# Attention scores in two row tiles of the array side by side

## The chip, the cores and the metric

The kernel runs on one core of a Trainium2 chip. The metric is the device time of one execution in microseconds, the median of several runs. One further execution was taken with the hardware profiler; its rows are shown below. Engines: PE is TensorE (PEld its weight loads), DVE is VectorE, ACT is ScalarE, POOL is GpSimd, SP issues DMAs.

## The reference, cut to what matters

A cross attention over a short context, then a routed feed-forward layer; B = 4, S = 1024, D = 256, 16 heads of 16, 77 keys a batch.

```python
xn = layernorm(x)
q, k, v = xn @ Wq.T + bq, ctx @ Wk.T + bk, ctx @ Wv.T + bv      # 16 heads of 16
scores = einsum('bhqd,bhkd->bhqk', q, k) / sqrt(16)              # 77 keys
p = softmax(where(mask == 0, -1e9, scores))
x = x + (p @ v, heads joined) @ Wo.T + bo
xt = layernorm(x)
top 2 of 8 experts by softmax(xt @ gate.T);  y = sum over the two of x2 * x3
x = x + y + silu(xt @ sw1.T) * (xt @ sw2.T) @ sw3.T
```

## The kernel before, in words

The 4096 tokens are worked on in eight groups of 512, four tiles of 128 queries each. Step s computes the attention of group s, and between its pieces what follows the attention of group s - 1 (output projection, second layer norm, gate, routing) and the queries of group s + 1. After the eight steps come the shared feed-forward part, the routed experts in 72 tiles, and the sums; the change touches nothing there. The order of work is written out by hand for each engine, and the engines meet in semaphores (`Event`): `x_done.wait(eng, s, k)` waits for the k-th signal of step s.

TensorE's order in a full step (`step`, L1484): scores of tile 0; transposes of the attention output of the group before (`attn_T`, L1452); scores of tile 1; its output projection (`out_proj`, L1457); transposes of tile 0's probabilities (`probs_T`, L1412), scores of tile 2, the rest of these transposes, tile 0's product with the values (`probs_V`, L1428), then tile 1's; transposes of the second layer norm (`xn2_T`, L1467); scores of tile 3; part of tile 2's transposes, the gate (`gate_logits`, L1472), transposes of the next group's xn, tile 2's and tile 3's rest mixed with the next group's queries (`q_half`, L1528).

VectorE takes each tile through `softmax` (L993): the maxima over the keys, bank by bank (L1000), and scores minus maximum into `prob` (L1007), in the order maximum 0, maximum 1, subtraction 0, maximum 2, subtractions 1 and 2. `BANK_HEADS` gives the banks six, six and four heads; `s_done` counts the banks that are ready, `sub_done` those that have been read. Between the softmaxes stand the low halves of attnT, x2T and xnT (L923), layer norm statistics (L907), the routing (L1045 to L1097) and the division by the sums (`norm`, L1024 and L1028). ScalarE takes the exponential, copies transposes and high halves out of PSUM (L706, L732), normalises (L713) and copies the gate's result to `lgs` (L737).

The queries of a tile are kept transposed, `qT`: 128 rows are eight heads of 16, `half` 0 or 1 says which eight. The keys are kept in `kbd` as a block diagonal of 128 rows and 8 x 77 = 616 columns for each half, with zeros where a row's head is not the column's. Both are split into a high and a low part, and `PASSES` multiplies three combinations. A helper, `product` (L1354), issues the three matmuls, so that all of them have line L1358. Every matmul is preceded by a load of its weights.

Of the kernel before, what the change touches and what calls it, by code (L numbers as in the profile page):

```python
# [14 lines left out]
P = 128  # L15
B, S, D = 4, 1024, 256
SK = 77
H, DK = 16, 16
# [5 lines left out]
GB_B = S // GT  # L24
TT = GT // P
DC = D // P
IC = I2 // P
HH = H // DC
# [23 lines left out]

HI, LO = 0, 1
PASSES = ((HI, HI), (HI, LO), (LO, HI))


def chunk_head(c):
# [32 lines left out]
def xattn_ffn_kernel(nc, x, ctxT, mask, mask_rows, wq, wk, wv, wo, bq, bk, bv, bo, gate, w13, w2, b13, b2,  # L90
# [7 lines left out]
    with ExitStack() as ctx:  # L98
# [3 lines left out]
        def sem(name):  # L102
            return ctx.enter_context(nc.semaphore(name))

        def event(name, per=1):
            return Event(sem(name), per)
# [8 lines left out]
        def sb1(name, shape, dt=F32):  # L115
            return sb(name, shape, dt, ph1)
# [3 lines left out]
        kbd = sb1("kbd", [P, B, 2, DC, HH * SK], F32R)  # L120
# [41 lines left out]
        qT = sb1("qT", [P, 2, DC, GT], F32R)  # L162
# [82 lines left out]
        def sb3(name, shape, dt=F32):  # L245
# [20 lines left out]
        SB, PTB, PVB, GB = ps[0:3], ps[3:5], ps[5], ps[6:8]  # L266
# [31 lines left out]
        xnT_done, xnT_hi, xnT_lo, q_done, q_hi, q_lo = (event(n, DC) for n in (  # L298
            "xnT_done", "xnT_hi", "xnT_lo", "q_done", "q_hi", "q_lo"))
        s_done, mx_done = event("s_done", 3 * TT), event("mx_done", 3 * TT)  # L300
        sub_done = event("sub_done", 3 * TT)
        exp_done, pv_done, rs_done, norm_done = (event(n, TT) for n in (
            "exp_done", "pv_done", "rs_done", "norm_done"))
# [1043 lines left out]
        def _(pe):  # L1347
# [6 lines left out]
            def product(o, lhsT, rhs, first=True, last=True, **kw):  # L1354


                for n, (a, b) in enumerate(PASSES):
                    ins = nc.tensor.matmul(o, lhsT(a), rhs(b), start=first and n == 0,  # L1358
                                           stop=last and n == len(PASSES) - 1, **kw)
                return ins  # L1360
# [29 lines left out]
            def scores(s, t):  # L1390
                if t == 0:
                    q_lo.wait(pe, s)
                if isinstance(s, int) and s < GB_B * 2 and s % GB_B == 0 and t == 0:
                    pe.wait_ge(s_kbd, 1 if s == 0 else B)
                b = bass.ds(s // GB_B, 1)

                def score(o, half, c0, c1):
                    return product(o, lambda hl: qT[:, hl, half, t * P:(t + 1) * P],
                                   lambda hl: kbd[:, b, hl, half, c0:c1].rearrange("p a n -> p (a n)"))

                if isinstance(s, int) and s == 0 and t == 0:
                    pe.wait_ge(s_vaug, B)
                n0, n1 = 6 * SK, HH * SK
                sub_done.wait(pe, s, 3 * (t - 1))
                score(SB[0][:, 0:n0], 0, 0, n0).then_inc(s_done.sem, 1)
                sub_done.wait(pe, s, 3 * (t - 1) + 1)
                score(SB[1][:, 0:n1 - n0], 0, n0, n1)
                score(SB[1][:, n1 - n0:n0], 1, 0, 2 * n0 - n1).then_inc(s_done.sem, 1)
                sub_done.wait(pe, s, 3 * (t - 1) + 2)
                score(SB[2][:, 0:2 * (n1 - n0)], 1, 2 * n0 - n1, n1).then_inc(s_done.sem, 1)  # L1410

            def probs_T(s, t, parts):  # L1412

# [70 lines left out]
            def step(s, ffn, att, front):  # L1484
                g = s - 1
                if att:
                    scores(s, 0)
# [4 lines left out]
                if att:  # L1492
                    scores(s, 1)
# [4 lines left out]
                if att:  # L1498
                    probs_T(s, 0, (0, 1))
                    scores(s, 2)  # L1500
                    probs_T(s, 0, (2,))
                    probs_V(s, 0)
                    probs_T(s, 1, (0, 1, 2))
                    probs_V(s, 1)
# [240 lines left out]
```

## Time and profile before

| | us |
|---|---|
| median of 3 runs | 681.48 (680.51 to 684.44) |
| profiled execution, its own time | 680.22 |
| its span in the profile | 678.4 |
| the eight attention steps | about 28 to 314 of the span |

The profiled execution is one of its own; what is worked out from its rows is to be set against its 680.22 us. Step 0 starts at 27.8 us of the span, step 1 at 62.7, step 2 at 97.4, step 3 at 131.7, step 4 at 168.4, step 5 at 205.0, step 6 at 242.8, step 7 at 280.6 (first score matmul of each).

### The profile page before, as it was taken

Reading aid. Unit: us, or ns where it says so; the run is one execution under the profiler, and the core shown is the slowest. Engines: PE = TensorE matmul, PEld = TensorE weight load, DVE = VectorE, ACT = ScalarE, POOL = GpSimd, SP = SyncE. Lnnn points to the kernel's source line nnn. Section 1 sums busy time; section 2 is a strip of 40 time slices with the busy share of each in tenths; the row PEclk is TensorE's granted clock in tenths of the full one; section 3 lists DMA queues with packets and bytes.
Section 4 is the critical chain, followed back from the end, with each engine's and each line's share of the span. In section 5 each row is a group of like instructions: output and inputs, shape, how many; then the busy total and the mean of one; then the engine's idle time right before and its main releaser. Section 6 shows DMA issues by size and latency. Waiting matters only on the chain.

```text
span 678.4 us, 13789 instructions
## 1 busy us (share of the span) xinstructions
PE 609.7 (90%) x4016; PEld 540.5 (80%) x4016; DVE 505.4 (75%) x1185; ACT 310.3 (46%) x634; POOL 228.4 (34%) x339
## 2 busy tenths in 40 slices
PE   5699989998999889898849989899999999999995
PEld 3598988887888888797838878788888788878884
DVE  4975878787887888877527767788888788866665
ACT  2144557574664738475643443343434334332231
POOL 3028202616070514352516501444444444430000
PEclk9899999999998989998978989999999999999999
DMA  8001222424242404146756865433333333328984
GB/s 255 29 2 32 71 85 64 157 64 157 63 157 63 141 17 149 41 148 225 273 225 217 309 220 181 142 102 110 96 110 98 95 109 94 109 91 286 318 288 150
DMA packets 58984, 94.00 MB, mean 139 GB/s; under 512 B 5801, under 2 KB 48169, under 8 KB 56617
## 3 DMA queue, kind: packets, MB, share of 16 engines
q1 hardware_dynamic: 50928, 72.68, 33.1%
q0 software_dynamic: 7184, 20.10, 8.1%
q8 instruction: 34, 0.56, 0.3%
q10 hardware_dynamic: 808, 0.42, 0.3%
q14 instruction: 30, 0.24, 0.1%
HBM read 54.22 MB, written 38.96 MB: 137 GB/s over the span
## 4 chain that ended last, share of the span: by engine, by line
PE 44%; DVE 17%; DMA 14%; issue 10%; ACT 8%; POOL 4%; SPq 1%; DVEq 0%; POOLq 0%; ACTq 0%
PE ps L1358 32%; DMA ys_scratch<-ye,yidx 8%; PE ps L1435 5%; PE ps L1424 3%; DMA xs<-xs_scratch 3%; DVE prob L1007 3%; DVE mx L1000 2%; DVE st L907 2%; DMA w_raw<-in_w 2%; DVE attnT L923 2%; ACT xn L713 1%; ACT probT L706 1%; ACT prob L698 1%; PE ps L1632 1%; POOL xs_scratch L623 1%
## 5 line engine op out<-in xcount | busy, mean ns | idle before, releaser
L1358 PE MATMUL ps<-we_sb,xsT 128*128 x432 | 111.8, 394 | 0.0
L679 POOL DMA_INDIRECT ys_scratch<-ye,yidx x72 | 70.6, 980 | 111.6 <-DMA ys_scratch<-ye,yidx 79.8
L1358 PE MATMUL ps<-x2t_sb,sw_sb 128*128 (+1 forms) x384 | 95.7, 400 | 0.0
L1358 PEld LDWEIGHTS ps<-we_sb,xsT 128*128 128x128 f32 x432 | 76.4, 189 | 12.4
L1358 PEld LDWEIGHTS ps<-x2t_sb,sw_sb 128*128 128x128 f32 x384 | 72.1, 194 | 14.1 <-issue 0.3
L1358 PE MATMUL ps<-kbd,qT 128*128 128x308 f32 (+2 forms) x384 | 71.3, 334 | 9.3 <-DVE qT L1161 7.9
L1435 PE MATMUL ps<-vblk,probT 128*128 128x102 f32 x640 | 78.9, 279 | 0.0
L1435 PEld LDWEIGHTS ps<-vblk,probT 128*128 128x128 f32 x640 | 76.5, 195 | 1.7 <-DVE attn L1028 0.2
L870 ACT ACTIVATE hT<-ps 128x256 fp32r<-128x256 f32 x72 | 27.7, 384 | 107.5 <-PE ps L1655 107.5
L706 ACT ACTIVATE probT<-ps 128x512 f32<-128x512 f32 (+1 forms) x96 | 47.3, 520 | 61.7 <-PE ps L1424 60.1
L623 POOL DMA_INDIRECT xs_scratch<-scaled,posi x64 | 65.3, 1020 | 25.1 <-issue 17.1
L1358 PEld LDWEIGHTS ps<-kbd,qT 128*128 128x128 f32 x384 | 58.6, 198 | 16.6 <-DVE qT L1161 8.8
L1358 PE MATMUL ps<-we_sb,hT 128*128 x432 | 69.5, 297 | 0.3 <-DVE hT L1285 0.3
L1279 DVE TENSOR_TENSOR hb<-ps,b_sb 128x512 f32<-128x512 f32 x72 | 49.8, 692 | 25.6 <-PE ps L1358 25.6
L1358 PE MATMUL ps<-sw_sb,gs 128*128 128x256 f32 x384 | 53.9, 292 | 15.8 <-DVE gs L1219 15.8
L1358 PEld LDWEIGHTS ps<-sw_sb,gs 128*128 128x128 f32 x384 | 51.3, 198 | 20.3 <-DVE gs L1219 14.7
L592 POOL TENSOR_SCALAR ve<-mv 128x4 f32<-128x4 f32 x16 | 3.7, 231 | 187.6 <-DVE mv L912 187.5
L1000 DVE TENSOR_REDUCE mx<-ps 128x6 f32<-128x462 f32 (+1 forms) x96 | 53.4, 578 | 5.3 <-PE ps L1358 4.6
L1358 PEld LDWEIGHTS ps<-we_sb,hT 128*128 128x128 f32 x432 | 56.1, 189 | 0.6 <-issue 0.5
L1007 DVE TENSOR_TENSOR prob<-ps,mx 128x462 f32<-128x462 f32 (+1 forms) x96 | 52.6, 576 | 0.0
L1214 DVE TENSOR_TENSOR gf<-ga,ps 128x512 f32<-128x512 f32 x32 | 21.9, 684 | 38.4 <-ACT ga L831 38.4
L1424 PE MATMUL ps<-cst,prob 128*128 128x128 f32 x320 | 46.5, 276 | 4.5 <-ACT prob L698 2.5
(154 smaller groups left out, 1051.0 us busy)
## 6 DMA issues: line engine op xcount, KB each, us to landing
xs<-xs_scratch SPq DMA_DIRECT2D x72, 130.0 KB, 2.1
x2t_scratch<-x2T SPq DMA_DIRECT2D x8, 1024.0 KB
x2t_sb<-x2t_scratch SPq DMA_DIRECT2D x8, 1024.0 KB, 7.6
xa<-in_x SPq DMA_DIRECT2D x8, 512.0 KB, 4.3
xr<-in_x SPq DMA_DIRECT2D x8, 512.0 KB, 4.7
x_scratch<-x SPq DMA_DIRECT2D x8, 512.0 KB, 3.1
x_sb<-x_scratch SPq DMA_DIRECT2D x8, 512.0 KB, 5.2
w_raw<-in_w SPq DMA_DIRECT2D x8, 512.0 KB, 4.3
```

Source lines behind the costliest of these rows:

```text
L623: pool.indirect_dma_start(xs_d, bass.IndirectOffsetOnAxis(posi[:, i:i + 1], 0), scaled[:, i, :], None,).then_inc(scat.sem, 16)
L679: pool.indirect_dma_start(ys_d, bass.IndirectOffsetOnAxis(yidx[:, j:j + 1], 0), ye[:, j, :], None).then_inc(y_out[j].sem, 16)
L706: nc.scalar.activation(probT[:, 4 * j:4 * j + n, :], PTB[(3 * t + j) % 2][:, 0:n * P].rearrange("p (c t) -> p c t", t=P), ACT.Copy).then_i ...
L870: nc.scalar.activation(hT[:, (j + 1) % 2, HI], ps[4 + (j + 1) % 2][:, 0:HID].rearrange("p (c t) -> p c t", t=P), ACT.Copy).then_inc(hT_hi. ...
L907: last = nc.vector.bn_stats(st[:, t, :], src[:, t, :])
L1000: nc.vector.reduce_max(mx[:, h0:h1], SB[j][:, 0:(h1 - h0) * SK].rearrange("p (h k) -> p h k", k=SK), axis=AX).then_inc(mx_done.sem, 1)
L1007: nc.vector.tensor_tensor(pr[:, h0:h1, :], SB[j][:, 0:(h1 - h0) * SK].rearrange("p (h k) -> p h k", k=SK), mx[:, h0:h1].unsqueeze(2).broad ...
L1214: nc.vector.tensor_tensor(gf[:, i % 2, :], ga[:, i % 2, :], ps[2 * (i % 2) + 1][:, :], ALU.mult).then_inc(gf_ok.sem, 1)
L1279: nc.vector.tensor_tensor(hb[:, j, :], ps[2 + j % 2][:, :], b13_sb[:, e, :].rearrange("p a n -> p (a n)"), ALU.add).then_inc(hb_ok.sem, 1)
L1358: ins = nc.tensor.matmul(o, lhsT(a), rhs(b), start=first and n == 0, stop=last and n == len(PASSES) - 1, **kw)
L1424: last = nc.tensor.transpose(PTB[(3 * t + j) % 2][:, (ch % 4) * P:(ch % 4 + 1) * P], prob[:, t % 2, ch * P:(ch + 1) * P], ident)
L1435: last = nc.tensor.matmul(PVB[:, c0:c0 + VN], probT[:, ch, :], vblk[:, b, ch, :].rearrange("p a n -> p (a n)"), start=(ch == 0), stop=(ch ...
```

## The change

Each half of eight heads is cut at row 64 into two row tiles of four heads. A matmul takes 64 rows of `qT` and of `kbd` (rows 0 to 63 or 64 to 127) and only those columns that its four heads own: 308 for four heads, 154 for two. A bank's six heads are then put together from a matmul of four heads and one of two, and the heads get another order (`SLOT_HEADS`), for which the rows of Wq, bq, Wk and bk are permuted ahead of the launch. `side_by_side` issues the matmuls of two row tiles in turn, which write to different banks. A tile has 18 matmuls in place of 12. The wait ahead of a tile's scores changes too: where each bank waited for its own subtraction of the tile before, the whole block now waits for the last of the three (`3 * (t - 1) + 2`). A new event, `low_done`, orders the second use of the third bank. The batch index is a plain number in place of a dynamic slice.

```diff
+HALF_ROWS = P // 2
+SLOT_HEADS = (0, 1, 2, 3, 6, 7, 8, 9, 4, 5, 12, 13, 10, 11, 14, 15)
...
+        low_done = event("low_done", TT)
...
-                b = bass.ds(s // GB_B, 1)
-
-                def score(o, half, c0, c1):
-                    return product(o, lambda hl: qT[:, hl, half, t * P:(t + 1) * P],
-                                   lambda hl: kbd[:, b, hl, half, c0:c1].rearrange("p a n -> p (a n)"))
-
-                if isinstance(s, int) and s == 0 and t == 0:
+                b = s // GB_B
+
+                def score(bank, o0, rows, half, c0, n):
+
+                    r0 = rows * HALF_ROWS
+                    for m, (q, k) in enumerate(PASSES):
+                        yield nc.tensor.matmul(bank[:, o0:o0 + n], qT[r0:r0 + HALF_ROWS, q, half, t * P:(t + 1) * P],
+                                               kbd[r0:r0 + HALF_ROWS, b, k, half, c0:c0 + n],
+                                               start=m == 0, stop=m == len(PASSES) - 1)
+
+                def side_by_side(one, other):
+
+                    for done_one, done_other in zip(one, other):
+                        pass
+                    return done_one, done_other
+
+                if s == 0 and t == 0:
                     pe.wait_ge(s_vaug, B)
-                n0, n1 = 6 * SK, HH * SK
-                sub_done.wait(pe, s, 3 * (t - 1))
-                score(SB[0][:, 0:n0], 0, 0, n0).then_inc(s_done.sem, 1)
-                sub_done.wait(pe, s, 3 * (t - 1) + 1)
-                score(SB[1][:, 0:n1 - n0], 0, n0, n1)
-                score(SB[1][:, n1 - n0:n0], 1, 0, 2 * n0 - n1).then_inc(s_done.sem, 1)
+                n2, n4 = 2 * SK, 4 * SK
                 sub_done.wait(pe, s, 3 * (t - 1) + 2)
-                score(SB[2][:, 0:2 * (n1 - n0)], 1, 2 * n0 - n1, n1).then_inc(s_done.sem, 1)
+                _, done_low = side_by_side(score(SB[0], n4, 0, 1, 0, n2), score(SB[2], n2, 1, 1, n4 + n2, n2))
+                done_low.then_inc(low_done.sem, 1)
+                done_a, _ = side_by_side(score(SB[0], 0, 0, 0, 0, n4), score(SB[1], 0, 1, 0, n4, n4))
+                done_a.then_inc(s_done.sem, 1)
+                low_done.wait(pe, s, t)
+                done_b, done_c = side_by_side(score(SB[1], n4, 1, 1, n4, n2), score(SB[2], 0, 0, 1, n2, n2))
+                done_b.then_inc(s_done.sem, 1)
+                done_c.then_inc(s_done.sem, 1)
...
+    by_slot = np.concatenate([np.arange(h * DK, (h + 1) * DK) for h in SLOT_HEADS])
+    for name in ("Wq", "bq", "Wk", "bk"):
+        a[name] = a[name][by_slot]
```

## Rows read from the trace of the kernel before

**Rows 1.** The page, part 1: busy time, share of span, instructions.

```profile
PE 609.7 (90%) x4016; PEld 540.5 (80%) x4016; DVE 505.4 (75%) x1185; ACT 310.3 (46%) x634; POOL 228.4 (34%) x339
```

**Rows 2.** Busy time by stretch, one step each; first number its length.

```profile
core 0: us, PE busy (x) PEld busy (x) DVE busy (x) ACT busy (x) POOL busy (x), PEclk, DMA share, GB/s
97.40:131.90 34.50, 32.41 (x250) 29.82 (x250) 27.48 (x82) 21.95 (x42) 13.44 (x20) 1.00 0.33 108
...
168.40:204.90 36.50, 32.62 (x249) 29.85 (x249) 30.31 (x83) 21.95 (x42) 13.89 (x20) 1.00 0.31 102
204.90:242.80 37.90, 33.95 (x250) 31.41 (x250) 30.49 (x84) 21.95 (x42) 13.88 (x20) 0.95 0.29 98
242.80:280.60 37.80, 33.90 (x249) 31.26 (x249) 30.34 (x83) 21.95 (x42) 13.90 (x20) 0.96 0.25 85
```

**Rows 3.** Order of time, step 3, TensorE: start, length, what, idle before.

```profile
131.69 1.84 PEld L1358 LDWEIGHTS ps<-kbd,qT 128*128 128x128 f32 x12
131.72 2.07 PE L1358 MATMUL ps<-kbd,qT 128*128 128x462 f32 x12
...
133.49 0.94 PEld L1351 LDWEIGHTS ps<-cst,attn 128*128 128x128 f32 x8
133.63 1.03 PE L1351 MATMUL ps<-cst,attn 128*128 128x128 f32 x8
...
134.71 2.38 PE L1358 MATMUL ps<-kbd,qT 128*128 128x462 f32 x12
...
137.22 2.89 PEld L1358 LDWEIGHTS ps<-wo_sb,attnT 128*128 128x128 f32 x24 [0.38 <-DVE attnT L923]
...
140.92 1.85 PEld L1358 LDWEIGHTS ps<-kbd,qT 128*128 128x128 f32 x12
...
142.72 0.28 PEld L1424 LDWEIGHTS ps<-cst,prob 128*128 128x128 f32 x2
...
142.97 2.31 PEld L1435 LDWEIGHTS ps<-vblk,probT 128*128 128x128 f32 x20
...
145.18 0.91 PEld L1424 LDWEIGHTS ps<-cst,prob 128*128 128x128 f32 x8
```

**Rows 4.** Order of time, VectorE: four of step 3, the last of step 4.

```profile
134.96 1.02 DVE L1007 TENSOR_TENSOR prob<-ps,mx 128x462 f32<-128x462 f32 x2
...
135.89 1.28 DVE L923 TENSOR_TENSOR attnT<-ps,attnT 128x512 fp32r<-128x512 f32 x2
...
139.11 1.02 DVE L1007 TENSOR_TENSOR prob<-ps,mx 128x462 f32<-128x462 f32 x2
...
145.49 0.26 DVE L1024 RECIPROCAL rsum<-ps 128x16 f32<-128x16 f32 x1 [2.25 <-PE ps L1435]
...
169.38 1.40 DVE L1000 TENSOR_REDUCE mx<-ps 128x6 f32<-128x462 f32 x2 [0.43 <-PE ps L1358]
```

**Rows 5.** Order of time, step 3: ScalarE's normalise, TensorE's transposes of xn.

```profile
152.90 2.08 ACT L713 ACTIVATE xn<-xa,nm,rs 128x256 f32<-128x256 f32 x4 [0.79 <-POOL nm L597]
...
156.18 1.06 PE L1351 MATMUL ps<-cst,xn 128*128 128x128 f32 x8 [0.64 <-ACT lgs L737]
```

**Rows 6.** Two of five lulls of TensorE; posM by its line (ns min/median/max).

```profile
168.38 2.07 PE L1358 MATMUL ps<-kbd,qT 128*128 128x462 f32 x12 [1.85 <-DVE qT L1161]
...
309.77 0.18 PE L1443 MATMUL ps<-sel,tri_b 128*128 128x32 bf16 x1 [1.99 <-DVE sel L1067]
...
L1088 DVE TENSOR_TENSOR posM<-onehot,posA x8: 224/1652/3104, 94.5 to 358.0; 128x64 f32<-128x64 f32 x8
```

**Rows 7.** Granted clock after lulls: busy time by stretch, columns as rows 2.

```profile
168.40:171.80 3.40, 3.34 (x22) 3.02 (x23) 2.81 (x7) 0.87 (x2) 0.00 (x0) 1.00 0.00 0
204.90:208.30 3.40, 3.34 (x12) 3.19 (x13) 1.66 (x5) 0.00 (x0) 0.00 (x0) 0.53 0.00 0
...
310.60:314.00 3.40, 3.40 (x20) 3.40 (x19) 3.05 (x7) 3.31 (x4) 0.00 (x0) 0.55 0.84 351
```

**Rows 8.** Instructions that read kbd: count, ns min/median/max, first and last start.

```profile
L1358 PEld LDWEIGHTS ps<-kbd,qT x384: 186/190/338, 27.8 to 301.4; 128*128 128x128 f32 x192
L1358 PE MATMUL ps<-kbd,qT x384: 234/305/755, 27.8 to 301.5; 128*128 128x308 f32 x96, 128*128 128x462 f32 x64, 128*128 128x154 f32 x32
```

## Prediction

> **What bounds the kernel now.** I read the page first: TensorE is busy for 90% of the span [rows 1]. That average hides that the change touches the eight attention steps alone, so the next view is the busy time by step [rows 2]. One step takes 34.5 to 37.9 us and holds 32 to 34 us of matmul; VectorE has 27 to 31 us in it. Neither leaves the other much air, so I followed one step (s = 3) in order of time and asked at each of its four score blocks, one for each tile t of 128 queries, who waits for whom.
>
> A score block is twelve weight loads and matmuls. From its first load to the first load of what follows it takes 133.49 - 131.69 = 1.80 us, and the same again in tile 2 (142.72 - 140.92) [rows 3]. Between the blocks the reader should see three things. In tile 1 the block is stretched to 2.38 us, since each of its banks waits for VectorE to have subtracted tile 0's maxima there, and the output projection behind it starts at 137.22, right when VectorE has the last of attnT ready (135.89 + 1.28 = 137.17) [rows 3, 4]. In tile 2 it is VectorE that waits: the reciprocal of tile 0's sums starts after 2.25 us of idling for TensorE [rows 4], so what TensorE saves there arrives. In tile 3 ScalarE sets the pace: from the normalise at 152.90 it copies probT and lgs without a pause, and TensorE stands 0.64 us for lgs before it transposes xn at 156.18 [rows 5].
>
> **What one pair of load and matmul costs.** From start to start: 20 pairs of 102 columns take 145.18 - 142.97 = 2.21 us, 0.11 us each, which is no longer the columns' price but the load's; 24 loads ahead of 256 columns take 2.89 us, so (2.89 - 0.19) / 23 = 0.117 us a pair with 0.19 us for the last load [rows 3, 8]. At one column a cycle of the 2.4 GHz level 308 columns are 0.128 us and 462 are 0.193. With 0.11 us for each of the three pairs of 154 columns, the block's 1.80 us closes if every longer pair has 0.014 us on top: 0.142 us for 308 columns, 0.206 us for 462 (3 x 0.206 + 3 x 0.11 + 6 x 0.142 = 1.80).
>
> **The change, part by part.** It removes 12 pairs a tile and adds 18: in each of two row tiles six of 154 columns and three of 308. The columns through one row tile fall from 3696 to 1848, the loads rise by half. VectorE's six instructions a tile, the banks they read and everything on ScalarE and GpSimd are the same; the heads' new order is made ahead of the launch. The wait for low_done asks for matmuls with six pairs between, and costs nothing.
>
> No matmul of 64 rows is in the trace, so the block's new length has bounds only. If the two row tiles load and stream beside each other, a block is 3 x (0.11 + 0.142 + 0.11) = 1.09 us. If the loads queue up one behind the other, it is 18 x 0.11 = 1.98 us; if loads hide but no two matmuls run together, 12 x 0.11 + 6 x 0.142 = 2.17 us. I take 1.09 us, as two tiles use different partitions of qT and kbd and different banks, and keep both ends.
>
> Tile 0: the first bank is ready after the pairs of 154 and of 308 columns, 3 x (0.11 + 0.142) = 0.76 us, where it was 3 x 0.206 = 0.62. VectorE's first maximum is already tied to that moment (it starts 1.00 us after the block in step 4, having waited 0.43 us [rows 4]), so it is 0.14 us later. The transposes of attn come 0.71 us earlier, but what they feed on VectorE stands behind the softmax of tile 0: no gain.
>
> Tile 1: this block now waits for all three subtractions of tile 0. The last ends at 134.96 + 1.02 = 135.98, and 0.14 us later by the above; with 0.04 us for the signal the block would end its 1.09 us at 137.25, and attnT is ready at 137.31 [rows 4]. The output projection thus slips by the same 0.14 us and no more. What is queued on TensorE behind the wait is that projection and all that follows; it needs attnT anyway.
>
> Tile 2: the subtraction it waits for is over at 139.11 + 1.02 = 140.13, before TensorE arrives at 140.92 [rows 3, 4]. The block is 0.71 us shorter. VectorE is idle for 2.25 us there, so the reciprocal, the softmax of tile 2, the statistics of the next group, GpSimd's scale and ScalarE's normalise all move up by 0.71 us.
>
> Tile 3: the 0.71 us is spent in a longer wait for lgs. If ScalarE gave that cover up, the gain would double.
>
> Sum: +0.14 - 0.71 = -0.57 us a step, and eight steps give -4.6 us. Steps 0 and 7 are priced like the rest.
>
> **What the new wait does to the clock.** The transposes of attn end at 133.63 + 1.03 - 0.71 = 133.95 and the block of tile 1 starts at 135.98 + 0.14 + 0.04 = 136.16 [rows 3, 4]: a lull of TensorE of 2.2 us in every step, where the block of tile 1 started 0.05 us after the transposes. The trace has lulls of nearly that length already: in four steps TensorE waits 1.85 to 1.88 us ahead of tile 0, as VectorE's posM takes up to 3.10 us where its shortest took 0.22, and once 1.99 us in step 7 [rows 6]. After three of these five the granted clock fell to 0.52 to 0.55, to the 1.2 GHz level, over the 3.4 us shown; after the others it stayed at 1.00 [rows 7]. The steps with such a fall are 37.9 and 37.8 us long, those with the lull alone 36.5 [rows 2], so a fall costs 1.35 us. With three in five, eight new lulls give between four and five falls, 4.5 x 1.35 = +6.1 us. Bounds: none (0) and all eight (+10.8).
>
> **Changing between array shapes.** At the borders of today's blocks nothing stops: the load for the transposes starts at 133.49, and the score matmuls ahead of it end at 131.72 + 2.07 = 133.79 [rows 3]. I take 0 for a border of 128-row and 64-row matmuls. The upper bound is that the array empties and the next load lies bare, 0.2 us each for the tail of a matmul beyond its columns (their shortest took 0.234 us, of which 154 columns are 0.064) and 0.19 us for a load [rows 8], 0.4 us in all. On the path are the way into tile 0 where no lull precedes it (three steps), the way out of tile 1, and both borders of tile 2: 3 + 3 x 8 = 27 borders, so 0.2 us each would be +5.4 us and 0.4 us +10.8.
>
> The Trainium skill ("TensorEngine Tiling (Array Packing)", Key Properties) says that a change of the tiling mode drains TensorE, while separate tiles may load weights and multiply in parallel. By its second half a block would be the 1.09 us above; by its first the borders cost what the last rival below gives. No row here shows such a border or two tiles.
>
> **The forecast.** 680.22 - 4.6 + 6.1 = 681.7 us in the profiled execution. The median of the runs is 681.48, 1.3 us above it, so 683.0 us: no change that can be told from noise (0.5%, 3.4 us, is about what a measurement here resolves). Its own range, none to eight falls, is 677 to 688. Chance 0.35.
>
> **The rivals.**
> The clock holds. The lull alone costs nothing; -4.6 us gives 677. For it: after two of five such lulls the clock stayed up. Against it: the lulls are a little longer and there are eight. It decides when at most one falls (-4.6 + 1.35 is about the 0.5%). Chance 0.20.
>
> The row tiles share the weight path. Then the first bank is ready after 12 x 0.11 = 1.32 us, 0.70 late; the projection starts at 135.98 + 0.70 + 0.04 + 1.98 = 138.70, 1.48 us late in all; tile 2 loses another 0.18. That is 1.66 us a step, +13.3 us: 695. With matmuls one after another instead (then the change does not do what it says), 0.89 for the first bank, 1.86 for the projection, 0.37 in tile 2, +17.8 us: 699. For it: every load in the trace costs 0.11 us, whatever the matmul. Against it: nothing, as no row has two row tiles. Between the ends the sum crosses zero at a block of about 1.4 us (first bank 0.33 later, projection 0.53, tile 2 0.40 shorter). Chance 0.25.
>
> The borders drain. 27 x 0.2 us on top of -4.6 us leaves +0.8, and with the falls +6.9: 688, 682 to 694 over the number of falls. Chance 0.20. For it: a tail and a bare load are there to be laid open, and no row has a border of this kind; against it: today's borders overlap. The drain that the Trainium skill states (page and section above) is this rival.
>
> **How the numbers follow.** Faster by over 0.5%: most of the held clock (0.17) and 0.05 of the forecast with one or no fall, 0.22. Within 0.5%: 0.03, 0.20 of the forecast and 0.07 of the draining borders, 0.30. Slower: 0.10, 0.25 and 0.13, 0.48. From 676 to 697 the range holds the clock that stays up and the shared weight path at its cheaper end; what is left out is the dearer end of that, part of the worst borders, and a gain above 0.8%.
>
> **What would show it.** In the changed kernel: eighteen loads and matmuls a tile whose rows of one row tile overlap the other's in time, and a block of about 1.1 us in tile 2 (near 2.0 would be the shared path). The border of tile 2 to the transposes behind it: a bare gap of 0.2 us or more would be a drain. In tile 1 TensorE should wait some 2.2 us for VectorE's L1007 line, and the granted clock should be near 0.5 after about half of these waits. The wait of the reciprocal for TensorE should shrink from 2.25 to 1.5 us, that for lgs grow from 0.64 to about 1.3. I am wrong if ScalarE's order no longer holds tile 3's saving back, or if posM's long instruction comes and goes with the shifted times, as that is worth 2 us a step.

## The result, and the profile after

The change makes the kernel slower: 699.44 us (median of four runs, 696.84 to 702.93) against 681.00 us (679.27 to 684.44), a ratio of 1.027 (1.021 to 1.033). The prediction said 683 us and at most 697. Ratios, with their 95% intervals, compare only runs of the faster of the two states that the runs fell into, so they can differ a little from the quotient of the medians, which are of all runs. The profiled execution took 702.93 us, with a span of 701.1 us where it was 678.4. Lines of the kernel move by 5: L1363 is `product`, L1406 the scores, L1441 and L1452 the transposes of the probabilities and their product with the values, L1005 and L1012 the softmax on VectorE, L742 the copy of lgs.

The page of the changed kernel: busy time of the engines, and the granted clock in 40 slices of 17.5 us.

```profile
PE 614.5 (88%) x4208; PEld 545.7 (78%) x4208; DVE 505.4 (72%) x1185; ACT 310.7 (44%) x634; POOL 227.0 (32%) x339
...
PEclk9779999999997989999997989999999999999999
```

VectorE has the very same 505.4 us as in [rows 1]. TensorE has 4.8 us more, though its score blocks got shorter. So the first suspicion falls on the clock row, and the next view is busy time by step (length, busy time of each engine with its count, granted clock, DMA share, GB/s): steps 0 to 3 and step 5.

```profile
core 0: us, PE busy (x) PEld busy (x) DVE busy (x) ACT busy (x) POOL busy (x), PEclk, DMA share, GB/s
27.80:68.80 41.00, 36.82 (x272) 34.84 (x272) 24.06 (x53) 14.88 (x24) 16.95 (x17) 0.79 0.05 14
68.80:105.70 36.90, 33.11 (x276) 30.69 (x275) 27.44 (x82) 18.89 (x34) 6.58 (x10) 0.91 0.21 72
105.70:142.15 36.45, 31.52 (x275) 29.14 (x274) 29.54 (x83) 21.95 (x42) 13.96 (x20) 0.95 0.30 103
142.15:179.84 37.69, 33.01 (x273) 30.41 (x274) 29.44 (x83) 21.94 (x42) 13.90 (x20) 0.91 0.29 99
...
217.50:256.80 39.30, 35.79 (x273) 33.14 (x273) 29.58 (x83) 22.06 (x42) 13.91 (x20) 0.83 0.28 95
```

In [rows 2] the undisturbed step had 34.5 us at a clock of 1.00. Now every step stands below 0.96. Step 0 is the worst: 41.0 us, where it ran from 27.8 to 62.7, 34.9 us.

By the start of step 7 the changed kernel is 14.0 us late (294.6 against 280.6), 6.1 of them from step 0; at the first output of the experts it is 15.7 us late (433.2 against 417.5). The rest of the 22.7 us is lost between the first and the last output of the experts, 192.4 us against 185.4. No instruction is changed there, and in the experiments below that stretch took 185.0 to 192.3 us, in no order that follows the edits. The medians differ by 18.4 us.

TensorE in order of time, step 3 of the changed kernel (start, length, idle time before it and what ended it).

```profile
142.15 1.32 PE L1406 MATMUL ps<-kbd,qT 64*128 64x154 f32 x18 [1.11 <-DVE qT L1166]
143.40 1.09 PE L1356 MATMUL ps<-cst,attn 128*128 128x128 f32 x8
146.38 2.15 PE L1406 MATMUL ps<-kbd,qT 64*128 64x154 f32 x18 [1.89 <-DVE prob L1012]
148.46 3.72 PE L1363 MATMUL ps<-wo_sb,attnT 128*128 128x256 f32 x24
...
167.62 1.94 PE L1356 MATMUL ps<-cst,xn 128*128 128x128 f32 x8 [1.05 <-ACT lgs L742]
```

The block of tile 0 takes 1.32 us where [rows 3] had 2.07: the change does what it says. The block of tile 1 waits 1.89 us for VectorE, and then it and the projection behind it run long: 2.15 us for the same 18 matmuls, 3.72 us for a projection that took 3.0 to 3.1. The same again at the end: TensorE waits 1.05 us for lgs (0.64 in [rows 5]), and eight transposes take 1.94 us in place of 1.06. VectorE in the same step:

```profile
143.28 1.19 DVE L1005 TENSOR_REDUCE mx<-ps 128x6 f32<-128x462 f32 x2 [0.57 <-PE ps L1406]
...
145.31 1.01 DVE L1012 TENSOR_TENSOR prob<-ps,mx 128x462 f32<-128x462 f32 x2
...
156.93 0.26 DVE L1029 RECIPROCAL rsum<-ps 128x16 f32<-128x16 f32 x1 [2.09 <-PE ps L1452]
```

The reciprocal, which waited 2.25 us for TensorE in [rows 4], still waits 2.09: what the block of tile 2 saves, the slow projection ahead of it has spent. Granted clock behind these waits (same columns as the steps above), a counterpart to [rows 7]:

```profile
30.80:44.40 13.60, 12.43 (x73) 11.82 (x74) 6.64 (x13) 3.36 (x5) 0.00 (x0) 0.51 0.00 1
...
146.80:150.20 3.40, 3.40 (x24) 3.26 (x23) 2.84 (x7) 1.59 (x3) 0.00 (x0) 0.53 0.00 0
167.20:170.60 3.40, 2.98 (x15) 3.01 (x16) 2.30 (x18) 0.85 (x4) 2.79 (x3) 0.51 0.94 310
218.30:228.50 10.20, 9.44 (x56) 8.76 (x53) 8.02 (x15) 3.22 (x5) 0.00 (x0) 0.50 0.01 2
```

0.50 to 0.53 is the 1.2 GHz level. Such a stretch begins behind the wait of tile 1 in six of the eight steps (all but 2 and 5), and behind the wait for lgs in five of the six steps that have one. In step 5 it began earlier, at 218.3 us, behind a wait for qT ahead of tile 0, and the block of tile 1 (221.85) already ran in it:

```profile
217.51 1.68 PE L1406 MATMUL ps<-kbd,qT 64*128 64x154 f32 x18 [1.87 <-DVE qT L1166]
```

The stretches shown are 3.4 us long in step 3, 13.6 in step 0 and 10.2 in step 5. Added up from 20 to 330 us, the kernel before had 13.7 us at that level, the changed one 64.9; in each, 3.4 us of it stand ahead of step 0. TensorE's waits in 20 to 330 us (total, times, longest):

```profile
PE ps L1406 <- DVE prob L1012: 14.9, 8, 2.8
PE ps L1356 <- ACT lgs L742: 6.7, 6, 1.4
PE ps L1406 <- DVE qT L1166: 6.0, 6, 1.9
```

The first is new. The wait for lgs was 4.5 us in six, and that for qT 7.9 us in five.

### The profile page after: what moved, and what is told of

It is laid out like the page before. It is cut to its first block, busy times and chain, and to the rows that moved or that the text cites. A ratio compares the mean times of both kernels' runs of the same rounds, so it can differ in the third digit from the quotient of the medians.

```text
span 701.1 us, 14173 instructions
## 1 busy us (share of the span) xinstructions
PE 614.5 (88%) x4208; PEld 545.7 (78%) x4208; DVE 505.4 (72%) x1185; ACT 310.7 (44%) x634; POOL 227.0 (32%) x339
## 4 chain that ended last, share of the span: by engine, by line
PE 40%; DMA 19%; DVE 17%; issue 10%; ACT 7%; POOL 4%; SPq 2%; DVEq 1%; POOLq 0%; ACTq 0%
PE ps L1363 22%; DMA ys_scratch<-ye,yidx 8%; PE ps L1452 6%; DMA xs<-xs_scratch 5%; PE ps L1406 5%; PE ps L1441 4%; DVE prob L1012 3%; DVE mx L1005 2%; DVE st L912 2%; DMA w_raw<-in_w 2%; ACT xn L718 1%; PE ps L1356 1%; ACT probT L711 1%; POOL ys_scratch L684 1%; SPq L474 1%
## 5 line engine op out<-in xcount | busy, mean ns | idle before, releaser
L1363 PE MATMUL ps<-we_sb,xsT 128*128 x432 | 112.5, 396 | 0.0
L1363 PE MATMUL ps<-x2t_sb,sw_sb 128*128 (+1 forms) x384 | 95.7, 399 | 1.6 <-DMA x2t_sb<-x2t_scratch 1.6
L1363 PEld LDWEIGHTS ps<-we_sb,xsT 128*128 128x128 f32 x432 | 76.8, 190 | 12.8
L1363 PEld LDWEIGHTS ps<-x2t_sb,sw_sb 128*128 128x128 f32 x384 | 72.1, 194 | 15.7 <-issue 1.8
L1452 PE MATMUL ps<-vblk,probT 128*128 128x102 f32 x640 | 83.9, 289 | 0.0
L1452 PEld LDWEIGHTS ps<-vblk,probT 128*128 128x128 f32 x640 | 82.2, 207 | 1.6 <-DVE attn L1033 0.2
L875 ACT ACTIVATE hT<-ps 128x256 fp32r<-128x256 f32 x72 | 27.7, 384 | 109.3 <-PE ps L1672 109.3
L1363 PE MATMUL ps<-we_sb,hT 128*128 x432 | 70.4, 299 | 0.2 <-DVE hT L1290 0.2
L1363 PE MATMUL ps<-sw_sb,gs 128*128 128x256 f32 x384 | 54.3, 293 | 16.1 <-DVE gs L1224 16.1
L1363 PEld LDWEIGHTS ps<-sw_sb,gs 128*128 128x128 f32 x384 | 51.8, 199 | 20.4 <-DVE gs L1224 14.1
L1406 PE MATMUL ps<-kbd,qT 64*128 64x154 f32 (+1 forms) x576 | 47.5, 312 | 20.9 <-DVE prob L1012 14.9
L1406 PEld LDWEIGHTS ps<-kbd,qT 64*128 64x128 f32 x576 | 42.2, 208 | 26.9 <-DVE prob L1012 16.9
L1363 PEld LDWEIGHTS ps<-we_sb,hT 128*128 128x128 f32 x432 | 56.9, 191 | 0.8 <-issue 0.4
L1005 DVE TENSOR_REDUCE mx<-ps 128x6 f32<-128x462 f32 (+1 forms) x96 | 52.8, 577 | 6.5 <-PE ps L1406 6.5
L1012 DVE TENSOR_TENSOR prob<-ps,mx 128x462 f32<-128x462 f32 (+1 forms) x96 | 52.5, 574 | 0.0
L1441 PE MATMUL ps<-cst,prob 128*128 128x128 f32 x320 | 49.6, 287 | 2.4 <-ACT probT L711 2.0
```

What stands on the lines that cost most here:

```text
L875: nc.scalar.activation(hT[:, (j + 1) % 2, HI], ps[4 + (j + 1) % 2][:, 0:HID].rearrange("p (c t) -> p c t", t=P), ACT.Copy).then_inc(hT_hi. ...
L1005: nc.vector.reduce_max(mx[:, h0:h1], SB[j][:, 0:(h1 - h0) * SK].rearrange("p (h k) -> p h k", k=SK), axis=AX).then_inc(mx_done.sem, 1)
L1012: nc.vector.tensor_tensor(pr[:, h0:h1, :], SB[j][:, 0:(h1 - h0) * SK].rearrange("p (h k) -> p h k", k=SK), mx[:, h0:h1].unsqueeze(2).broad ...
L1406: yield nc.tensor.matmul(bank[:, o0:o0 + n], qT[r0:r0 + HALF_ROWS, q, half, t * P:(t + 1) * P], kbd[r0:r0 + HALF_ROWS, b, k, half, c0:c0 + n],
L1441: last = nc.tensor.transpose(PTB[(3 * t + j) % 2][:, (ch % 4) * P:(ch % 4 + 1) * P], prob[:, t % 2, ch * P:(ch + 1) * P], ident)
L1452: last = nc.tensor.matmul(PVB[:, c0:c0 + VN], probT[:, ch, :], vblk[:, b, ch, :].rearrange("p a n -> p (a n)"), start=(ch == 0), stop=(ch ...
```

## The experiments

The theory after this reading: the row tiles save time in each block, TensorE spends it in waits (tile 1, lgs), and the clock falls behind them. Three rivals: the coarse wait itself is what delays the step (W); matmuls of 64 rows bring the clock down by themselves, lull or none (R); the row tiles don't run side by side. Each comparison has its own runs of the kernel before, on the same chip.

**The wait alone.** The kernel before, 128-row matmuls, with only the three waits made into one.

```diff
-                sub_done.wait(pe, s, 3 * (t - 1))
+                sub_done.wait(pe, s, 3 * (t - 1) + 2)
                 score(SB[0][:, 0:n0], 0, 0, n0).then_inc(s_done.sem, 1)
-                sub_done.wait(pe, s, 3 * (t - 1) + 1)
...
-                sub_done.wait(pe, s, 3 * (t - 1) + 2)
```

> The kernel before (12 matmuls of 128 rows a tile) with the change's wait alone: the whole block waits for the last subtraction of the tile before. Theory C (the clock: the change loses because TensorE's new lulls let the granted clock fall, 19 falls of 3.4 us in the profile after against 4 before, about 1.7 us lost in each): lulls of some 1.3 us in tile 1, shorter than the 1.9 us that the change has, so some falls more than before but far from 19; the wait itself costs (135.98 + 0.04 + 1.80) - 137.22 = 0.6 us a step, 5 us; 684 to 692 us. Theory W (the wait as such costs the whole 18 us): 699 us with the clock as before.

Measured: 688.37 us against 685.42, ratio 1.006 (1.003 to 1.009). Its waits:

```profile
PE ps L1358 <- DVE prob L1007: 11.7, 8, 2.2
```

The wait of tile 1 is there, 2.2 us in step 0 and at most 1.4 us in the others, since the longer block fills the rest. The clock is at half rate for 23.9 us from 20 to 330 us. The wait alone costs 0.6%, so theory W is out; the other 2% come with the rest of the change. One thing here is easily missed: only one fall of the clock stands behind the wait of tile 1 (step 0). Four stand behind the wait for lgs, in steps 1, 3, 4 and 5, though that wait is as long as in the kernel before (0.64 us, 1.27 in step 1), where none followed it. Step 3 of this run:

```profile
161.44 1.62 PE L1351 MATMUL ps<-cst,xn 128*128 128x128 f32 x8 [0.64 <-ACT lgs L737]
```

```profile
161.80:165.20 3.40, 3.40 (x19) 3.40 (x17) 2.56 (x17) 1.67 (x4) 2.49 (x4) 0.50 0.84 288
```

**Eighteen matmuls, all 128 rows.** The changed kernel with the order, the wait and the count of the change, but each matmul over all rows (the rows that come in addition are zero in those columns of kbd).

```diff
-                    r0 = rows * HALF_ROWS
...
-                        yield nc.tensor.matmul(bank[:, o0:o0 + n], qT[r0:r0 + HALF_ROWS, q, half, t * P:(t + 1) * P],
-                                               kbd[r0:r0 + HALF_ROWS, b, k, half, c0:c0 + n],
+                        yield nc.tensor.matmul(bank[:, o0:o0 + n], qT[:, q, half, t * P:(t + 1) * P],
+                                               kbd[:, b, k, half, c0:c0 + n],
```

> The changed kernel with its 18 matmuls a tile taken over all 128 rows (the other half's rows of kbd are zeros in these columns), so nothing runs side by side; order, banks and waits as changed. Block about 2.0 to 2.2 us. By the prediction's sum for matmuls one after another +18 us: 699 us with a clock much as before, as the lulls are 0.9 us shorter; so about the same time as the change for another reason. Theory R expects the clock back at about 0.97. If the time is well above 700 us, the side by side work is worth something even so.

Measured: 708.84 us, ratio 1.041 (1.033 to 1.048), more than the 699 expected. A block of it that no fall of the clock touches, and one of the changed kernel's step 3 above (1.32 us), differ in the rows alone:

```profile
78.42 2.38 PE L1405 MATMUL ps<-kbd,qT 128*128 128x154 f32 x18
```

```profile
L1406 PEld LDWEIGHTS ps<-kbd,qT x576: 182/188/335, 27.8 to 316.0; 64*128 64x128 f32 x192
L1406 PE MATMUL ps<-kbd,qT x576: 228/299/543, 27.8 to 316.1; 64*128 64x154 f32 x128, 64*128 64x308 f32 x64
```

The second fence is the changed kernel by instruction (ns: shortest, median, longest): a single load or matmul takes much what it took in [rows 8]. The block is shorter because two run at a time. The rival of the shared path is out.

The clock falls here too, with all 128 rows: behind the wait of tile 1, 1.7 us long in this kernel, in seven of the eight steps, for 3.4 us each. Step 3:

```profile
147.21 2.20 PE L1405 MATMUL ps<-kbd,qT 128*128 128x154 f32 x9 [1.66 <-DVE prob L1012]
```

```profile
147.50:150.90 3.40, 3.40 (x17) 3.40 (x17) 1.50 (x3) 1.72 (x3) 0.00 (x0) 0.50 0.00 0
```

So a fall behind that wait does not need matmuls of 64 rows. In step 0, where the wait is 2.5 us, none followed it.

**Both lulls filled.** The changed kernel with matmuls of no use (512 columns of Wq into a bank that is free) ahead of the two waits.

```diff
+            def fill(bank, n):
+                for _ in range(n):
+                    nc.tensor.matmul(bank[:, :], wq_sb[:, HI, 0, 0:P], wq_sb[:, HI, :, :].rearrange("p a n -> p (a n)"),
+                                     start=True, stop=True)
...
+                if t == 1:
+                    fill(PTB[0] if s else GB[1], 7 if s else 10)
                 sub_done.wait(pe, s, 3 * (t - 1) + 2)
...
+                        fill(GB[1], 4)
                         lgs_ok.wait(pe, g)
```

> The changed kernel, with matmuls added whose result nobody reads: seven of 512 columns (ten in step 0) between the transposes of attn and the wait in tile 1, and four ahead of the wait for lgs in tile 3. They fill the lulls and end before what is waited for. Theory C: the falls in the attention steps mostly vanish, and the sum of the prediction without falls shows: 674 to 682 us. Theory R (matmuls of 64 rows themselves bring the clock down, lull or not): falls stay, 692 us or more. Theory W: 699 us.

Measured: 670.57 us, ratio 0.982 (0.977 to 0.987), below the 674 to 682 expected; from 26 to 295 us the clock never falls. With the same 64-row matmuls the time goes from 2.7% above the kernel before to 1.8% below it, so these matmuls don't bring the clock down by themselves, and theory R is out. So is theory W once more, as the wait is still there. But this run had another piece of luck: posM took at most 0.28 us in all steps, where it was up to 3.10 us before and after.

**One lull filled at a time.** The same with only the first fill, then with only the second.

```diff
-                        fill(GB[1], 4)
```

> The changed kernel with the added matmuls in tile 1 alone, none ahead of lgs. Theory C with both lulls at fault: the falls after tile 1's wait vanish, those after the wait for lgs stay (seven in the profile after, 1.4 to 1.7 us each): 682 to 692 us, between the change and the kernel with both lulls filled. If only tile 1's lull matters: the same as with both filled.

```diff
-                if t == 1:
-                    fill(PTB[0] if s else GB[1], 7 if s else 10)
```

> The changed kernel with the four added matmuls ahead of lgs alone, nothing in tile 1's lull of 1.9 us. If tile 1's lull lets the clock fall by itself: falls after about half of eight of them, 1.35 to 1.7 us each, and posM short: 675 to 683 us. If it takes both lulls: as with both filled, 670 to 672 us. Theory W (the wait as such): 690 us or more.

Measured: 685.59 us, ratio 1.002 (0.998 to 1.006), and 679.08 us, ratio 0.985 (0.974 to 0.996). These two can't be set against each other: posM took up to 3.10 us in the first and 0.29 us in the second. So posM had to be taken out of the comparison.

**posM.** posM is a small VectorE instruction of the routing, the product of onehot and posA. In step 3 of the kernel before it stands beside GpSimd's addition of bo to xr (L640), 2.36 us long. VectorE's line, then GpSimd's:

```profile
163.67 3.09 DVE L1088 TENSOR_TENSOR posM<-onehot,posA 128x64 f32<-128x64 f32 x1
```

```profile
164.31 2.36 POOL L640 TENSOR_TENSOR xr<-xr,bo_sb 128x1024 f32<-128x1024 f32 x1
```

posM ends 0.09 us after the addition. The Trainium skill ("SBUF — State Buffer", section "SBUF: two separate sides") says that VectorE and GpSimd share a pair of ports which one instruction holds to its end, and which a VectorE operation needs when it has two inputs in SBUF and a GpSimd operation reads SBUF. posM has two such inputs, and its end fits. Its start does not settle it, as posM is recorded 0.64 us before the addition; which of the two held the ports first is not shown here. The next kernel is the kernel before, with the addition issued ahead of the scatters.

```diff
-                if ffn and not (isinstance(g, int) and g == 0):
-                    scatter(g - 1)
                 if att:
...
                                             ALU.add).then_inc(xr_ok.sem, 1)
+                if ffn and not (isinstance(g, int) and g == 0):
+                    scatter(g - 1)
```

> The kernel before with GpSimd's addition of bo to xr moved ahead of the scatters of its step, so that it does not stand beside VectorE's posM any more. If posM's 3 us come from that addition: posM 0.22 us in all steps, the lulls ahead of tile 0 gone, and with them the two falls behind them; 4 x 2 + 2 x 1.35 + up to 2 us in step 7: 668 to 674 us. If not: 680 us.

Measured: 677.40 us against 689.20, ratio 0.986 (0.977 to 0.994), slower than the 668 to 674 expected. posM in step 3:

```profile
164.94 0.22 DVE L1088 TENSOR_TENSOR posM<-onehot,posA 128x64 f32<-128x64 f32 x1
```

It takes 0.22 us in all eight steps, and the waits of tile 0 are gone. Four of the steps 1 to 6 take 34.5 us; in the other two, 35.5 us long, the clock fell behind the wait for lgs, which the expectation had left out. Filling the lull at lgs in the kernel before, with two matmuls and the addition where it was, came out alike, but there posM again escaped the addition (0.295 us at most), so this run doesn't tell the two apart:

```diff
...
+                        fill(GB[1], 2)
                         lgs_ok.wait(pe, g)
```

> The kernel before, with two matmuls of 512 columns added ahead of the wait for lgs, whose result nobody reads: the control for the changed kernel with its lulls filled (670.57 us, where posM was never longer than 0.28 us and no fall lay in steps 0 to 6). If the gain there came from posM's and the clock's luck and not from the row tiles, this kernel has it too: steps of 34.5 us, posM short, falls only at the start and the end, 671 to 675 us. If the row tiles are what gained, it stays at 679 to 686 us. By the sum of the prediction the row tiles are worth 4.6 us at an equal clock.

Measured: 677.28 us, ratio 0.989 (0.980 to 0.997), above the 671 to 675 expected.

**The row tiles with posM out of the way.** The next four runs have the moved addition. The changed kernel with no fill:

> The changed kernel with the addition to xr moved ahead of the scatters and nothing filled. If the loss of the change is the clock's, it stays slower than its like without row tiles (677.4 us measured): falls after the waits for lgs and in tile 1, eight to fifteen of them, 685 to 697 us. If the loss was posM's, it comes down to 675 us.

The changed kernel with both fills, twice:

> The changed kernel with both lulls filled (added matmuls whose result nobody reads) and GpSimd's addition to xr ahead of the scatters. If posM was already short by chance in the kernel with both lulls filled, the same but for step 7, where onehot took 2.97 us: 667 to 671 us, and steady from run to run. It is the candidate for the fastest.

> The changed kernel with both lulls filled and the addition to xr moved, once more, beside its partner with 128 rows: 669 to 675 us, 2 us below the partner; no falls between step 0 and step 7.

The kernel before with two fills at lgs:

> The kernel before (128 rows) with both cures: two matmuls added ahead of lgs (their result is read by nobody) and GpSimd's addition to xr ahead of the scatters. It is the partner of the next kernel: same clock, no row tiles. Steps of 34.4 us without falls; 672 to 677 us. If the row tiles are worth the prediction's 0.57 us a step at an equal clock, this is 4.6 us slower than the next; by the traces of the kernels with filled lulls (34.2 against 34.4 to 34.5 us a step) about 2 us.

Measured: without fill 691.75 us, ratio 1.008 (1.004 to 1.012), 61.4 us at half rate from 20 to 330 us. The kernel before with the same move had a ratio of 0.986, so with posM short in both the change still costs about 2.2%: the loss is not posM's. With both fills 674.01 us, ratio 0.984 (0.975 to 0.992), and 674.67 us, ratio 0.984 (0.980 to 0.988), no fall in the steps. The kernel before with its fills 680.76 us, ratio 0.987 (0.980 to 0.994), with one fall left, in step 0. The first run with both fills and this last one came out above the times expected for them. In the kernel before, the fills add nothing that shows to the moved addition (0.987 and 0.986). But filling the lulls with useless work is worth 17 us to the changed kernel (691.75 to 674.67, same chip). Against the kernel before with its lulls filled, the row tiles show no difference in these runs that is beyond their intervals. The steps resolve it better. Steps 0 and 3 of the changed kernel with fills, then step 3 of the kernel before with fills:

```profile
28.10:62.40 34.30, 32.28 (x285) 29.69 (x284) 23.67 (x53) 14.78 (x24) 15.94 (x16) 1.00 0.05 17
...
130.70:164.80 34.10, 32.57 (x285) 29.39 (x284) 27.51 (x82) 21.97 (x42) 13.91 (x21) 1.00 0.32 110
```

```profile
132.80:167.30 34.50, 33.05 (x255) 30.09 (x253) 27.53 (x82) 21.96 (x42) 14.02 (x21) 1.00 0.32 110
```

At the same clock of 1.00, steps 1 to 6 take 204.85 and 206.70 us together: the row tiles save 0.31 us a step.

**Which lull.** With the moved addition, only the first fill, and only the second:

> The changed kernel with the addition to xr moved and only tile 1's lull filled (added matmuls, result read by nobody); the lull ahead of lgs, 1.0 to 1.4 us, is open. If tile 1's lull is the whole cause, as the prediction had it: 673 to 677 us, no falls in steps 1 to 6. If the wait for lgs has its share: some five falls behind it, 680 to 685 us.

> The changed kernel with the addition to xr moved and only the lull ahead of lgs filled; tile 1's lull of 1.9 us is open. If tile 1's lull brings falls by itself: 680 to 687 us, falls in five or more of the eight steps. If the two only do it together: 673 to 678 us.

Measured: 677.03 us, ratio 0.988 (0.984 to 0.992), and 683.16 us, ratio 0.995 (0.991 to 0.998). From the 1.008 without fill, the fill of tile 1 alone gives 2.0%, that of lgs alone 1.3%, both 2.4%. With tile 1 filled, two falls are left in steps 1 to 6, both behind lgs. With lgs filled, step 0 still has its long stretch and step 2 a fall behind the wait of tile 1; one in step 1 begins among the filling matmuls, with no wait beyond 0.3 us since tile 1's, 19 us earlier. Steps 3 to 7 have none, though the lull of tile 1 is as long as ever: three steps with falls, where five or more were expected. Without fills a fall followed five of eight waits of tile 1 and all six for lgs. So how often the clock falls behind one lull changes with what is done in the other. Of this kernel, step 0 and a piece of step 3, and the block ahead of that piece:

```profile
28.00:69.20 41.20, 37.02 (x274) 35.03 (x274) 24.07 (x53) 14.88 (x24) 17.00 (x17) 0.79 0.04 14
146.50:150.00 3.50, 3.50 (x35) 3.33 (x35) 3.46 (x8) 0.76 (x3) 0.00 (x0) 1.00 0.02 5
```

```profile
144.58 1.32 PE L1411 MATMUL ps<-kbd,qT 64*128 64x154 f32 x18 [1.89 <-DVE prob L1012]
```

**Less fill.** Both fills, but three matmuls ahead of tile 1 (four in step 0) in place of seven (ten).

```diff
-                    fill(PTB[0] if s else GB[1], 7 if s else 10)
+                    fill(PTB[0] if s else GB[1], 3 if s else 4)
```

> The changed kernel with the addition to xr moved, four matmuls added ahead of lgs, and three in place of seven in tile 1 (four in place of ten in step 0), results read by nobody: the lull there is about 1.1 us in place of 0.2 to 0.3 or 1.9. If a lull of 1.1 us lets the clock fall, some falls in tile 1 and 675 to 683 us; if only lulls near 2 us do, 670 to 675 us and no falls.

Measured: 678.83 us, ratio 0.990 (0.986 to 0.993). The waits of tile 1:

```profile
PE ps L1411 <- DVE prob L1012: 10.1, 8, 1.7
```

1.2 us of lull is left in steps 1 to 7 and brings no fall; 1.7 us in step 0 brings the stretch of 13.7 us again. Yet behind lgs 1.05 to 1.4 us did bring falls in the changed kernel. The length of the lull alone doesn't decide.

## Why the prediction was wrong

**The step that failed** is the one on what the new wait does to the clock. It put four to five falls of 1.35 us each behind tile 1's wait, +6.1 us, and none elsewhere; even its upper bound, all eight, was +10.8. The size can be worked out over steps 0 to 6. Without falls and without posM's waits they would take 34.9 + 206.70 = 241.6 us before (its own step 0, six steps with fills) and 34.3 + 204.85 = 239.1 us after (both from the kernel with fills). They took 252.8 and 266.8. So 11.2 us were lost to falls and posM before, 27.7 after: +16.5 us where the forecast had +6.1 for all eight steps, and more of it clock than that, as the waits for qT fell from 7.9 to 6.0 us. Three things made it so large:

- Six waits of eight in tile 1 were followed by a fall, not 4.5. In a seventh step, 5, the clock had fallen before it, behind a wait that posM made, and stayed down for 10.2 us.
- A fall was priced at 1.35 us from steps with one short stretch. In step 0 the clock stayed at half rate for 13.6 us and fell for another 3.4 us at 57.9, and the step lost 6.7 us (41.0 against 34.3 with the lulls filled), as much as the whole term.
- Tile 3. The prediction had its saving "spent in a longer wait for lgs" and priced that at nothing. The longer wait, 1.05 us in step 3 for 0.64, is a lull as well, and five of six such waits were followed by a fall. Its length alone is not the reason: in the run with the wait alone one of 0.64 us was followed by a fall in three steps, and with tile 1 filled and the addition moved only two of six such waits were. This is the cover that should have been asked about: the time costs nothing there, the idleness does.

**Right: the block.** Forecast 1.09 us, where tiles that did not run together would have taken 1.98 or 2.17; the eighteen loads take 1.17 us, and 1.25 us to the next load. **Right: the first bank.** VectorE's maximum starts 143.28 - 142.15 = 1.13 us after the block, as forecast 0.14 later than the 1.00 of [rows 4], to 0.01. **Off, the slip of tile 1:** the projection was to be 0.14 us late. Without falls it starts 5.48 us after the step (136.15 - 130.67, with fills) against 5.51 in the kernel before with fills (138.35 - 132.84). The second and third bank come earlier than before, so the last subtraction ends 146.32 - 142.15 = 4.17 us after the block where the prediction had 4.43; the lull is 1.89 us, not 2.2.

**Off: borders at nothing.** Weight loads around the block of tile 2, the changed kernel with fills and then the kernel before with fills:

```profile
138.91 0.89 PEld L1448 LDWEIGHTS ps<-cst,prob 128*128 128x128 f32 x8
139.97 1.17 PEld L1411 LDWEIGHTS ps<-kbd,qT 64*128 64x128 f32 x18 [0.17 <-issue]
141.22 0.20 PEld L1448 LDWEIGHTS ps<-cst,prob 128*128 128x128 f32 x2
```

```profile
141.11 0.89 PEld L1429 LDWEIGHTS ps<-cst,prob 128*128 128x128 f32 x8
141.97 1.85 PEld L1358 LDWEIGHTS ps<-kbd,qT 128*128 128x128 f32 x12
143.76 0.28 PEld L1429 LDWEIGHTS ps<-cst,prob 128*128 128x128 f32 x2
```

Before a block of row tiles the loads stop for 0.17 us, which the block of 128 rows does not have: 1.06 us from the transposes to the block against 0.86. Behind it they stop for 0.08 us (141.14 to 141.22), where the loads of the 128-row block overlap the next ones by 0.06. The run with eighteen matmuls of 128 rows, in the same order and with the same waits, has neither pause:

```profile
77.53 0.89 PEld L1440 LDWEIGHTS ps<-cst,prob 128*128 128x128 f32 x8
78.39 2.25 PEld L1405 LDWEIGHTS ps<-kbd,qT 128*128 128x128 f32 x18
80.59 0.20 PEld L1440 LDWEIGHTS ps<-cst,prob 128*128 128x128 f32 x2
```

So the pauses come with the change of the array's shape. The Trainium skill ("TensorEngine Tiling (Array Packing)", Key Properties) states a drain there, and the trace agrees: 0.17 us on the way in, 0.08 on the way out. The rival of the draining borders had 27 of them at 0.2 us; two a step count, into tile 0 and into tile 2. By matmul starts a step's sum is: tile 1 -0.03, into tile 2 +0.18, the block -0.66 (1.25 against 1.91 us to the next matmul), behind it +0.06, into the next tile 0 +0.15, together -0.30 us where the forecast had -0.57.

**The rivals.** That the clock holds was wrong. With the lulls filled the kernel does run at 670 to 675 us, near that rival's 677, but not by its sum: the row tiles give 0.3 us a step there, some 2.5 us in all where it had 4.6, and the rest is the clock and posM. The shared weight path, whose range reached the measured time, is refuted by the 1.32 us of the block; that the time came out near its 699 is luck.

**Still open.** Why the same lull of 1.89 us is followed by a fall in steps 3, 4 and 6 of the changed kernel and by none there once lgs is filled. Why step 0 stays at half rate for 13.6 us while TensorE is busy for 91% of it. Behind the wait of tile 1 in step 0 five kernels with row tiles had 10.2 to 13.7 us of it, the two with 128 rows and that wait 3.4 us and none; so matmuls of 64 rows may well prolong a fall that they don't start, and no run tests that apart. And what moves the experts' stretch by up to 7 us between kernels with the same code there, which is 7.0 of the 22.7 us that the profiled execution lost.

**The fastest.** The changed kernel with both lulls filled beats both kernels, 670.57 to 674.67 us. Nearly the same comes with no row tiles and no useless work from moving GpSimd's addition alone, 677.40 us. Of the first, 0.3 us a step are due to the row tiles and the rest to the clock and posM.

## What to carry to other kernels

Work taken from an engine that then waits for another is not free when the engine is TensorE: each new or lengthened wait, also one that only takes up a saving, is to be priced with the half-rate stretch that may follow it, and that stretch can be longer than any in the stage so far (10.2 and 13.6 us here, where the steps of the kernel before had 3.4). To learn what a faster TensorE block is worth, fill the lulls and compare steps at the same granted clock. And ask of a small VectorE instruction that is sometimes ten times its length which GpSimd instruction stands beside it: reordering two GpSimd calls gave here more than the row tiles.

## What the runs showed of the hardware

Row tiles of 64 rows halve a block's time nearly as their name says (1.32 us against 2.38 for 18 matmuls), with single loads and matmuls hardly shorter, 0.10 to 0.17 us to enter and 0.08 to leave. Lulls of 0.64 to 1.9 us between busy stretches were followed by a fall to 1.2 GHz in some steps and not in others, and one of 1.7 to 2.8 us in step 0 by 10.2 to 13.7 us of it in each of the five kernels with row tiles that had it. VectorE's posM turned on a few hundredths of a us: with the addition next in GpSimd's order it took at most 0.3 us where it started up to 0.30 us after the last scatter, and 2.97 to 3.10 us where it started 0.33 to 0.47 us after (163.67 against 163.32 in step 3 of the kernel before). With the addition moved it took 0.22 us also at 0.36 to 0.66 us, so the scatter is not the cause.
